# Key scores taken from the key projection instead of a folded matrix, with the key stage in a new order on every engine

**Trace summary.** How to read it: one execution, slowest core, us unless ns; L and a number is a source line. 1 busy time by engine, 2 the same in 40 slices (tenths; PEclk the granted TensorE clock), 3 DMA queues, 4 the chain that set the end, 5 groups by cost and what they waited for, 6 DMA issues and landing times.

```text
span 906.0 us, 17600 instructions
## 1 busy us (share of the span) xinstructions
PE 825.4 (91%) x6217; PEld 523.3 (58%) x6217; DVE 640.7 (71%) x1345; ACT 481.0 (53%) x803; POOL 484.3 (53%) x393
## 2 busy tenths in 40 slices
PE   4699999999999979958599999999999999997876
PEld 3244555645456446735458658577586685773734
DVE  4856556374563964585798998998989989897412
ACT  3464636456364544342484683865837838557152
POOL 3553425243252323254587585886866868867222
PEclk9889999999999999868799999999999999999979
DMA  8500000000000000122141340432502404224000
GB/s 303 170 23 24 1 24 24 0 23 0 23 0 23 1 1 1 25 39 76 23 98 33 76 107 13 88 81 50 118 19 68 104 12 108 60 59 98 1 30 24
DMA packets 82717, 46.41 MB, mean 51 GB/s; under 512 B 71826, under 2 KB 75994, under 8 KB 82674
## 3 DMA queue, kind: packets, MB, share of 16 engines
q1 hardware_dynamic: 82674, 45.84, 20.1%
HBM read 24.79 MB, written 4.25 MB: 32 GB/s over the span
## 4 chain that ended last, share of the span: by engine, by line
PE 34%; issue 23%; POOL 21%; DVE 15%; ACT 5%; DMA 1%; POOLq 0%; DVEq 0%; SPq 0%; ACTq 0%
PE bank L638 8%; PE bank L654 6%; POOL kexp L473 6%; POOL w L473 4%; POOL work L535 3%; PE bank L904 3%; DVE xhat L1362 3%; POOL xhat L473 3%; PE bank L806 2%; PE bank L856 2%; PE bank L886 2%; POOL rstd L477 2%; PE bank L871 1%; POOL wkp_s L473 1%; PE bank L630 1%
## 5 line engine op out<-in xcount | busy, mean ns | idle before, releaser
L473 POOL TENSOR_TENSOR kexp<-scores,kexp 128x1024 f16<-128x1024 f32 x32 | 69.9, 2185 | 116.7 <-ACT kexp L1088 116.7
L473 POOL TENSOR_TENSOR wkp_s<-sq_f,wkp_s 128x512 f16<-128x512 f32 x64 | 82.5, 1290 | 82.4 <-DVE wkp_s L1544 82.4
L1386 DVE TENSOR_REDUCE kdg<-sq_f 128x8 f32<-128x512 f32 x64 | 43.8, 684 | 90.8 <-ACT sq_f L1078 90.8
L806 PE MATMUL bank<-hT,wq_s 128*128 (+1 forms) x384 | 100.8, 403 | 0.0
L638 PE MATMUL bank<-wk_s,hT 128*128 128x512 f16 x384 | 96.3, 388 | 3.8 <-issue 3.8
L886 PE MATMUL bank<-xhat,wi_s 128*128 128x512 f16 x384 | 95.3, 385 | 4.0 <-DVE wk_s L1644 2.6
L473 POOL TENSOR_TENSOR kexp<-wk_s,kexp 128x512 f16<-128x512 f32 x64 | 76.4, 1203 | 36.3 <-ACT kexp L1192 36.3
L638 PE MATMUL bank<-wkp_s,hT 128*128 128x512 f16 x384 | 95.5, 386 | 0.0
L904 PE MATMUL bank<-wo_s,kexp 128*128 128x256 f16 x768 | 89.8, 275 | 1.5 <-DVE wk_s L1644 1.5
L654 PE MATMUL bank<-kexp,xhat 128*128 128x512 f16 x384 | 89.0, 379 | 1.6 <-POOL kexp L473 0.9
L856 PE MATMUL bank<-featT,scores 128*128 128x256 f16 x768 | 87.7, 272 | 2.3 <-DVE wk_s L1644 2.2
(11 more groups left out here) (171 smaller groups left out, 1694.4 us busy)
## 6 DMA issues: line engine op xcount, KB each, us to landing
x_in<-in_L_attn_x SPq DMA_DIRECT2D x16, 512.0 KB, 3.4
out_x<-xhat SPq DMA_DIRECT2D x8, 512.0 KB
work<-k_scratch SPq DMA_DIRECT2D x7, 512.0 KB, 3.9
scores<-w SPq DMA_TRANSPOSE x128, 2.5
row_a<-rows_scratch SPq DMA_DIRECT2D x8, 256.0 KB, 3.4
hT<-in_wk_t SPq DMA_DIRECT2D x1, 1024.0 KB, 6.2
featT<-in_L_attn_Wk SPq DMA_DIRECT2D x1, 1024.0 KB, 8.7
kexp<-in_L_attn_Wq SPq DMA_DIRECT2D x1, 1024.0 KB, 7.9
```

The source lines that it names most:

```text
L473: return pool.tensor_tensor(out, value, hi, ALU.subtract)
L806: op = pe.matmul(bank[PROJ_BANKS[p % 2]][:, :], wq_s[:, st, c, p * P:(p + 1) * P], hT[:, b, mv, c, :], start=(a == 0 and c == 0), stop=(a ...
L1386: dve.tensor_reduce(kdg[s % 2][:, :], heads(sq_f[s % 2][:, :]), AX.X, ALU.add).then_inc(s_kdg, 1)
```

**Old kernel.**

| what | before |
|---|---|
| median of 3 runs | 907.36 us (904.47 to 908.97) |
| the profiled execution's own time, its span | 907.77 us, 906.0 us |
| PE busy | 825.4 us, 91% of the span |
| PEld busy | 523.3 us, 58% |
| DVE busy | 640.7 us, 71% |
| ACT busy | 481.0 us, 53% |
| POOL busy | 484.3 us, 53% |

**Reference program.**

```python
def softmax_kernel(data, P, is_query):
    dn = data.shape[-1] ** (-0.25)
    ratio = P.shape[0] ** (-0.5)
    dd = jnp.einsum('bhnd,md->bhnm', dn * data, P)
    diag = (jnp.sum(data * data, axis=-1) * 0.5 * dn * dn)[..., None]
    if is_query:
        mx = jnp.max(dd, axis=-1, keepdims=True)
    else:
        mx = jnp.max(dd)
    return ratio * (jnp.exp(dd - diag - mx) + EPS)
...
q, k, v = (proj(Wq), proj(Wk), proj(Wv))
qp = softmax_kernel(q, P, is_query=True)
kp = softmax_kernel(k, P, is_query=False)
k_cumsum = kp.sum(axis=-2)
D_inv = 1.0 / jnp.einsum('bhnm,bhm->bhn', qp, k_cumsum)
ctx = jnp.einsum('bhnm,bhne->bhme', kp, v)
out = jnp.einsum('bhme,bhnm,bhn->bhne', ctx, qp, D_inv)
...
h = _layernorm(x, axis=-1) * (1 + ca) + sa
x = x + ga * _L0_attn_ref(h, L0_attn_Wq, L0_attn_Wk, L0_attn_Wv, L0_attn_Wo, L0_attn_bo, L0_attn_P)
h = _layernorm(x, axis=-1) * (1 + cb) + sb
x = x + gb * _L0_ffn_ref(h, ...)
```

**Change tried.** The key stage takes over the way of the query stage. `projection`, `score`, `diag`, `projection_hi`, `square`, `projection_lo`, `square_hi`, `square_lower` and `score_max` are shared by keys and queries; for keys the subtraction (`key_scores`) writes `scores`, and the maximum is still one value for the whole batch. The folded matrix, its transposed weight in memory (1 MB) and its matmuls are gone. `scores` and `kexp` are now ordered by pair of heads and not by block of rows, so that the features of the first half of the heads need only the first half of the exponentials. Contexts are made in two halves, and the list of every engine interleaves batch b's units with the features, sums and first contexts of b-1 and the second contexts of b-2. The late weights' low halves move from POOL to DVE, and ScalarE scales them in one pass instead of two. The query stage keeps its order but for the steps of the last key batch. The core of the diff:

```diff
 SQ_UP = 1.0 / 256
-KEY_SQ = math.sqrt(0.5) * DN / W_UP
...
-FOLD_UP = 16.0
-KQ_BANKS, KS_BANKS, KM_BANK, KF_BANK = (0, 1), (2, 3, 4, 5), 6, 7
-FOLD_BANKS = ((0, 2), (1, 3))
 PROJ_BANKS = (0, 3)
+KEY_SCORE_BANKS = (1, 4)
 SCORE_BANK = 1
+KF_BANK, KM_BANK, KC_BANK = 5, 6, 7
 DIAG_BANK = Z_BANK = 2
...
         wk_s = sb("wk_s", [P, 2, DC, H * DH], F16)
-        wkp_s = sb("wkp_s", [P, 2, DC, H * M], F16)
+        halves = sb("halves", [P, 8 * T], F16)
         wi_s = sb("wi_s", [P, 2, DC, F], F16)
...
-        wkp_flat = wkp_s[:, :, :, :].rearrange("p s c n -> p (s c n)")
-        proj = [wkp_flat[:, 2 * T * i:2 * T * (i + 1)].rearrange("p (s t) -> p s t", s=2) for i in range(2)]
-        sq = [wkp_flat[:, 2 * T * (2 + i):2 * T * (3 + i)].rearrange("p (s t) -> p s t", s=2) for i in range(2)]
+        proj = [halves[:, 2 * T * i:2 * T * (i + 1)].rearrange("p (s t) -> p s t", s=2) for i in range(2)]
+        sq = [halves[:, 2 * T * (2 + i):2 * T * (3 + i)].rearrange("p (s t) -> p s t", s=2) for i in range(2)]
...
             sp.dma_start(pfeat_f[DH:P, M:P], pT).then_inc(s_pre, 16)
-            sp.dma_start(wkT_f, wkT.rearrange("(a p) d -> p a d", p=P)).then_inc(s_wkT, 16)
             sp.dma_start(wmod_s[:, :, 0:2 * D], wmod.rearrange("(c p) n -> p c n", p=P)[:, :, 0:2 * D]).then_inc(s_wmod[0], 16)
-            sp.dma_start(wk_f[:, :, :], wk.rearrange("(c p) n -> p c n", p=P)).then_inc(s_wk, 16)
+            for half in range(2):
+                cols = slice(T * half, T * (half + 1))
+                sp.dma_start(wk_f[:, :, cols], wk.rearrange("(c p) n -> p c n", p=P)[:, :, cols]).then_inc(s_wk[half], 16)
...
-            def key_product(s, b, w, dst):
-                j, half = s // 2, s % 2
+            def projection(g, p, b, w):
+                n = 8 * g + p
+                at_least(pe, s_pl, n - 1)
                 for a in range(3):
                     st, mv = PARTS[a]
                     for c in range(DC):
-                        op = pe.matmul(dst[:, :], hT[:, b, st, c, j * P:(j + 1) * P], w[:, mv, c, half * T:(half + 1) * T],
+                        op = pe.matmul(bank[PROJ_BANKS[p % 2]][:, :], w[:, st, c, p * P:(p + 1) * P], hT[:, b, mv, c, :],
                                        start=(a == 0 and c == 0), stop=(a == 2 and c == DC - 1))
-                return op
+                op.then_inc(s_pm, 1)
+
+            def score(g, p, to):
+                pe.wait_ge(s_pl, 8 * g + p + 1)
+                for j in range(TC):
+                    for a in range(3):
+                        st, mv = PARTS[a]
+                        op = pe.matmul(bank[to][:, j * P:(j + 1) * P], proj[p % 2][:, st, j * P:(j + 1) * P], pfeat[:, mv, :],
+                                       start=(a == 0), stop=(a == 2))
+                op.then_inc(s_dd, 1)
+
+            def diag(g, p):
+                pe.wait_ge(s_sl, 8 * g + p + 1)
+                at_least(pe, s_sh, 8 * g + p)
+                for j in range(TC):
+                    for a in (HI, LO):
+                        op = pe.matmul(bank[DIAG_BANK][:, 2 * j:2 * j + 2], sq[p % 2][:, a, j * P:(j + 1) * P], head_half[:, :], start=(a == HI), stop=(a == LO))
+                op.then_inc(s_dg, 1)
+
+            def key_projection(b, p):
+                if p == 0:
+                    pe.wait_ge(s_hT, 2 * (b + 1))
+                if isinstance(b, int) and b == 0:
+                    pe.wait_ge(w_lo, 1 + p // 4)
+                projection(b, p, b, wk_s)
+
+            def key_score(b, p):
+                at_least(pe, s_ss, 8 * b + p - 1)
+                score(b, p, KEY_SCORE_BANKS[p % 2])
+
+            def max_row(b):
+                pe.wait_ge(s_bm, b + 1)
+                pe.matmul(bank[KM_BANK][:, 0:P], bmax[:, :].to_broadcast([P, P]), ident[:, :], start=True, stop=True).then_inc(s_mr, 1)
 
             def features(u, par, k):
                 half, c = k // 2, k % 2
                 if k == 0:
-                    pe.wait_ge(s_kh, 4 * u + 4)
                     pe.wait_ge(s_xl, u + 1)
-                else:
-                    pe.wait_ge(s_fte, 4 * u + k)
+                if c == 0:
+                    pe.wait_ge(s_kl, 4 * u + 2 * half + 2)
+                at_least(pe, s_fte, 4 * u + k)
                 for a in (0, 2, 1):
                     st, mv = PARTS[a]
-                    if k == 0 and mv == LO:
-                        pe.wait_ge(s_kl, 4 * u + 4)
                     for j in range(TC):
-                        op = pe.matmul(bank[KF_BANK][:, :], xhat2[par][:, st, j, c * P:(c + 1) * P], kx[:, mv, j, T * half:T * (half + 1)],
+                        op = pe.matmul(bank[KF_BANK][:, :], xhat2[par][:, st, j, c * P:(c + 1) * P], kexp[:, mv, 4 * half:4 * half + 4, j, :],
                                        start=(a == 0 and j == 0), stop=(a == 1 and j == TC - 1))
                 op.then_inc(s_ft, 1)
 
...
+            def contexts(u, half):
+                pe.wait_ge(s_fte, 4 * u + 2 * half + 2)
+                for p in range(4 * half, 4 * half + 4):
                     for c in range(DC):
-                        op = pe.matmul(bank[(KF_BANK, to)[p // 4]][:, p % 4 * P:(p % 4 + 1) * P], wv_s[:, c, p * P:(p + 1) * P],
+                        op = pe.matmul(bank[(KF_BANK, KC_BANK)[half]][:, p % 4 * P:(p % 4 + 1) * P], wv_s[:, c, p * P:(p + 1) * P],
...
 
-            def fold(half):
-                for c in range(DC):
-                    for q in range(4):
-                        p = 4 * half + q
-                        op = pe.matmul(bank[FOLD_BANKS[half][c]][:, q * P:(q + 1) * P], wkT_f[:, p, c * P:(c + 1) * P], pfeat_f[:, :], start=True, stop=True)
-                    op.then_inc(p_fold, 1)
-
...
-            def keys(b, par, has_u, has_next):
-
-                pe.wait_ge(s_hT, 2 * (b + 1))
-                for s in range(PR):
-                    n = 8 * b + s
-                    if not has_u and s < 2:
-                        pe.wait_ge(w_lo, s + 1)
-                        pe.wait_ge(p_fl, 2 * s + 2)
-                    if has_u or s >= 2:
-                        pe.wait_ge(s_ksq, n - 1)
-                    key_product(s, b, wk_s, bank[KQ_BANKS[s % 2]]).then_inc(s_kq, 1)
-                    if has_u or s >= 4:
-                        pe.wait_ge(s_kss, n - 3)
-                    elif s == 3:
-                        pe.wait_ge(p_modT, 1)
-                    if has_u and s == 3:
-                        pe.wait_ge(s_bma, b)
-                    if has_u and s == 4:
+            def keys(b, par, prev=True, prev2=True, nxt=True):
+                key_projection(b, 0)
+                if prev:
+                    key_score(b - 1, 7)
+                key_projection(b, 1)
+                if prev:
+                    diag(b - 1, 7)
+                    if isinstance(b, int) and b == 1:
                         pe.wait_ge(p_modT, 2)
+                    max_row(b - 1)
+                if prev2:
+                    contexts(b - 2, 1)
+                key_projection(b, 2)
+                key_score(b, 0)
+                key_score(b, 1)
+                diag(b, 0)
+                key_projection(b, 3)
+                key_projection(b, 4)
+                key_score(b, 2)
+                diag(b, 1)
+                if prev:
+                    features(b - 1, 1 - par, 0)
+                key_score(b, 3)
+                key_projection(b, 5)
+                if prev:
+                    features(b - 1, 1 - par, 1)
+                diag(b, 2)
+                if prev:
+                    sums(b - 1, 1 - par)
+                diag(b, 3)
+                key_score(b, 4)
+                key_projection(b, 6)
+                if prev:
+                    contexts(b - 1, 0)
+                key_projection(b, 7)
+                diag(b, 4)
+                key_score(b, 5)
+                if nxt:
+                    at_least(pe, s_sume, b)
+                    pe.wait_ge(s_xhat, b + 2)
+                    transpose_x(0, bank[KM_BANK])
+                if prev:
+                    pe.wait_ge(s_cxe, 2 * (b - 1) + 1)
+                    features(b - 1, 1 - par, 2)
+                diag(b, 5)
+                if nxt:
+                    if isinstance(b, int) and b == 1:
                         pe.wait_ge(p_gate, 1)
-                    key_product(s, b, wkp_s, bank[KS_BANKS[s % 4]]).then_inc(s_kdd, 1)
-                    if has_u and s >= 4:
-                        features(b - 1, 1 - par, s - 4)
-                    if has_next and s == 4:
-                        pe.wait_ge(s_xhat, b + 2)
-                        transpose_x(0, bank[KM_BANK])
-                    if has_next and s == 5:
-                        pe.wait_ge(s_hh, 4 * (b + 1) + 2)
-                        transpose_x(1, bank[KM_BANK])
-                max_row(b)
-                if not has_u:
+                    at_least(pe, s_cxe, 2 * (b - 1))
+                    transpose_x(1, bank[KC_BANK])
+                key_score(b, 6)
+                if prev:
```

(258 more changed lines are left out.)

503 lines of the change are left out of this document (211 added, 292 removed).

**Effect.** New time over old: 1.0163, so slower.

The changed kernel took 923.17 us (median of 4 runs, 922.15 to 924.29), the kernel before 907.14 us beside it: 1.0163 times as long, with an interval of 1.0141 to 1.0185. The profiled execution spans 920.4 us, where that of before spans 906.0.

A forecast was written before the change was run, and what follows sets the result against it. TensorE was taken to set the pace, so a key batch costs the sum of its matmuls; 907 - 16 (batches) - 4 (start) + 2 (change-over) + 2 (waits) = 891 us. Predicted 890 us, range 875 to 908.

The forecast's parts named there:

- What TensorE is given to do: Key batches: folded product removed, 11.7 us each; scores 6.7 and diagonal 2.7 us added; net 2.3 us shorter, about 16 over batches 1 to 7.
- VectorE's share grows to two thirds, which still fits: Key batches: VectorE gains some 0.7 us a unit, 6 us a batch, rising from half to about two thirds busy, under TensorE.
- 2 us for all waits: Key units: longer chain, only two projection buffers and in-order lists, so about 2 us added for waits.
- The other side that the prediction named: Key batches: hand-overs through two buffers stall TensorE 3 to 4 us each, 25 us in all, giving 914 us; slower had chance 0.12.
- The change-over gets at most 2 us: Behind the keys, before the queries: a chain of small steps gets a little more to do, at most 2 us added.
- The start: Start with batch 0: the fold's matmuls, copies and 1 MB load go, saving 4 us, called a guess.
- the sum of 891: Whole kernel: 907 - 16 - 4 + 2 + 2 = 891 us, from batches, start, change-over and waits.

**Why the prediction was wrong.**

It forecast 890 us and faster; the kernel took 923 us and was slower by 1.6%.

**Main cause.** The new computation is cheaper on TensorE, but its order on the other engines lets short steps hold up long ones. Two places carry most of it. In the change-over from keys to queries, exponentials and low halves of the last key batch stand too late in ScalarE's and GpSimd's lists: with them moved forward and nothing else, the time fell from 923.2 to 910.4 us. In the key batches, two short copies of VectorE run into a GpSimd subtraction ahead of the low half that TensorE needs: with these two moved and nothing else, it fell from 923.2 to 911.4 us. With both moved it was 898.1 us, 1.0% faster than the kernel before (0.9861 to 0.9934 of its time). The work of the change was not what cost time; the lists were.

**What TensorE is given to do: right in direction, too small in size.** The prediction took 11.7 us a batch off for the folded product and put 6.7 and 2.7 us on for scores and diagonal, 2.3 us in sum. These are busy times by line, and they count the overlap of neighbouring groups twice. By the starts in the traces the folded product held TensorE's list for 10.4 us a batch, and scores and diagonal hold it for 7.0. At full granted clock TensorE was busy 38.2 us in a key batch before and 34.8 after, 3.4 us less. With the two copies moved a key batch takes 36.1 us on average against 38.5 before. That these 2.4 us meet the forecast is partly luck: three of the five batches ran at a granted clock of 0.95 and took 36.6 to 36.7 us, the two at full clock 35.1 and 35.5.

**"VectorE's share grows to two thirds, which still fits": the step that failed in the key batches.** The share came out somewhat higher (37 to 39 of 50 us, three quarters), and it still fitted, but a share says nothing of who stands in front of whom. The prediction set 2 us for all waits; in five batches alone TensorE waited 7.4 us for low halves and 4.5 us for scores, and a batch gained 0.9 us instead of 2.3. In key batch 1, TensorE waited another 3.25 us behind such a copy, and six matmuls behind the wait took 2.74 us instead of 1.46. Over key batches 1 to 7 the kernel lost 4.4 us where 14 were to be gained. The other side that the prediction named was 3 to 4 us of stalls a batch, by the hand-over of each unit between three engines through two projection buffers. The waits were somewhat smaller (1.5 to 3.0 us in each of the five batches) and their cause was another: the buffers sufficed once the stretched copies no longer stood before the low half. What stretched them was GpSimd: the two-column copy took 1.98 us in the median, and 0.16 us in the same place once GpSimd's step was moved, which brought the kernel to 912.4 us. The Trainium skill, SBUF — State Buffer, section "SBUF: two separate sides", says that GpSimd shares a pair of ports with those VectorE instructions that run in a two-port mode or read two operands from SBUF, as an exclusive lock: whichever starts first holds it for its whole instruction, and the other one blocks. The traces agree: GpSimd's subtraction starts at 219.72 us and the copy at 219.88, and the copy ends at 221.86 with the subtraction at 221.84. The trace of before could have warned: in each of six key batches the first of VectorE's four normalising steps met a GpSimd subtraction and took 1.60 us, and the other three took 0.40 us.

**"The change-over gets at most 2 us": the step that failed between the keys and the queries.** It took 10.8 us more. The prediction counted the matmuls that were added there and did not go through the order of the three other lists, where the change had moved steps too. The copy of the first features ended 4.6 us after the features, and GpSimd stood idle for 17.6 us before a step that could not yet run while a ready one was behind it. Behind the waits TensorE's granted clock was lower, too: twelve matmuls took 5.30 us behind a gap instead of 2.75 us, at a granted clock of 0.59 from 355 to 362 us. With the order mended they took 2.75 us again, and the change-over was 113.5 us long against 114.8 before. Of the 12 us that this gave, 7.0 lie in waits ahead of the sets of features and 3.9 in the two sets that ran slowly.

**Not seen at all: the last key batch.** VectorE prepares the LoRA weights there, 7 us that were hidden before, when VectorE was half idle, and are not any more. The batch took 43.4 us instead of 37.0, and 38.2 in a kernel that leaves the preparation out (from maximum to maximum); that whole kernel took 919.2 us.

**The start: sized too high.** 4 us were set for the fold, its load and batch 0; 1.7 us came.

**What the mended kernel still misses.** With both moves it took 898.1 us, 7 us more than the sum of 891. Its profiled execution, the fastest of four, has a span of 893.0 us, 13.0 less than before. Key batches 1 to 7 give 9.0 of these where 16 were forecast: they gain 12.2 us up to the sixth, and the last one, with the LoRA preparation, loses 3.2. The change-over gives 1.5 us where 2 were to be lost, the start 1.8 and the rest 0.7.

**What to carry to other kernels.**

Where an engine's lists are fixed in order, a sum of busy times gives the time only if each list is gone through at the seams as well: ask of every step that the slowest engine waits for, what stands in front of it and what that is waiting for. Price short groups of matmuls by how far apart they start and not by their busy time, which here made a saving of 3.4 us a batch look like 2.3. When an engine goes from half to three quarters busy, look for the work that it used to hide (here a weight preparation) and for short copies that can meet GpSimd ahead of a step on the critical path. A slower result of a large change is then worth one look at the waits before the change is given up: two moves of a few lines made this one 1.0% faster than before.

**What the runs showed of the hardware.**

How long a copy of VectorE was held did not go by its size: 128x2 values took 1.98 us and 128x512 values 2.28 us beside a GpSimd subtraction of 2.1 us, against 0.16 and 0.42 us alone. These two began 0.1 to 0.2 us behind GpSimd's step and ended within 0.3 us of it. Where the copy of 128x512 values was first (222.38 us, GpSimd's subtraction at 222.44), the copy took 0.41 us and the subtraction 2.34 us instead of 2.13.

Not every step is held. In the same microsecond a step on one column (`neg_ref`, 0.14 us) ran freely, and so did the steps of the key batches that read a bank of PSUM: beside GpSimd the low half took 0.68 us and the maximum 0.69 us at most, as they did alone.

TensorE's granted clock can fall where it hardly waits. With the two copies moved, three of five key batches had a mean granted clock of 0.95 with TensorE busy for 36.3 to 36.4 of 36.6 to 36.7 us; before, all five had 1.00 with 38.2 of 38.5 us busy. No run here shows what makes the difference.
